# Attention with exact score maxima: the key tiles scored in another order, and a shared bank released one step earlier

### What is the reference?

```python
scores = jnp.einsum('bhid,bhjd->bhij', qh, kh)
pos = jnp.arange(l)
rel = jnp.clip(pos[None, :] - pos[:, None], -K, K) + K          # K = 64
bias_r = jnp.einsum('bhid,rd->bhir', qh, rel_pe)
bias = jnp.take_along_axis(bias_r, jnp.broadcast_to(rel[None, None], (b, h, l, l)), axis=-1)
attn = jax.nn.softmax(scores + bias, axis=-1)
out = jnp.einsum('bhij,bhjd->bhid', attn, vh)
```

### What does the change do?

The scores of a chunk are computed in a fixed order of tiles that begins with 5, 6, 7, 8 and puts the near tiles at pairs 2 (tile 0), 3 (tile 1), 4 (tile 2), 5 (tiles 3 and 4) and 10 (tile 31); the product with the values follows the same order. The six near adds of a chunk stay, over the same columns, at other places in VectorE's program: pairs 2 and 3 before the maxima of slots 30 and 31 of the chunk before, pairs 4, 5 and 10 before those of slots 2, 3 and 14 (four slots are a turn). VectorE's last step is cut in three: the addition of the quarters stays at the end of the chunk and gives the bank back (`sum_read`), the reciprocal and the division go to slots 1 and 2 of the next chunk. The reloads of two pieces of the keys wait for later scores, since their tiles are read later.

```diff
-    NEAR_SLOTS = (26, 27, 30, 23)
+    ORDER = (5, 6, 7, 8, 0, 9, 1, 10, 2, 11, 3, 4, 12, 13, 14, 15, 16, 17, 18, 19, 20, 31,
+             21, 22, 23, 24, 25, 26, 27, 28, 29, 30)
+    NEAR_SPANS = {2: [(0, 0, 192, 1, 64)], 3: [(0, 64, 320, 2, 0)], 4: [(0, 192, 448, 3, 0)],
+                  5: [(0, 320, 512, 4, 0), (1, 448, 512, 5, 0)], 10: [(1, 0, 64, 0, 192)]}
+    NEAR_PAIRS = tuple(NEAR_SPANS)
+    NEAR_SLOTS = {30: 2, 31: 3, 2: 4, 3: 5, 14: 10}
...
-        PIECES = ((0, 8, 3), (8, 16, 7), (16, 24, 11), (24, WIN_TILES, 15))
+        PIECES = ((0, 8, 5), (8, 16, 7), (16, 24, 12), (24, WIN_TILES, 15))
...
                 else:
-                    pe.wait_ge(normed, m + 2)
+                    pe.wait_ge(sum_read, m + 2)
...
-                cut = min(c + 1, TPC) * P
+                tile = ORDER[c]
+                cut = min(tile + 1, TPC) * P
                 out = scores[s % 2][:, c % 2, :]
-                mm = pe.matmul(out[:, 0:cut], keys[par][:, c * P:(c + 1) * P],
+                mm = pe.matmul(out[:, 0:cut], keys[par][:, tile * P:(tile + 1) * P],
                                queries[par][:, 0:cut], start=True, stop=True)
...
-                    mm = pe.matmul(out_ps[32 * i:32 * i + VW, :], values[par][:, 4 * q + i, :],
+                    mm = pe.matmul(out_ps[32 * i:32 * i + VW, :], values[par][:, ORDER[4 * q + i], :],
...
             def exp_pair(n, s):
-                if s in (0, 1, 2, PAIRS - 1):
-                    act.wait_ge(near_added, n * 4 + {0: 1, 1: 2, 2: 3, PAIRS - 1: 4}[s])
+                if s in NEAR_PAIRS:
+                    act.wait_ge(near_added, n * len(NEAR_PAIRS) + NEAR_PAIRS.index(s) + 1)
...
             def near_add(n, s):
-                spans = {0: [(0, 0, 192, 1, 64), (1, 64, 320, 2, 0)],
-                         1: [(0, 192, 448, 3, 0), (1, 320, 512, 4, 0)],
-                         2: [(0, 448, 512, 5, 0)],
-                         PAIRS - 1: [(1, 0, 64, 0, 192)]}[s]
                 dve.wait_ge(scores_ready, n * PAIRS + s + 1)
-                for tile, a, b, slab, u in spans:
+                for tile, a, b, slab, u in NEAR_SPANS[s]:
...
-            def finish(n):
-                h, c = place(n)
+            def add_quarters(n):
                 dve.wait_ge(out_summed, n + 2)
                 dve.wait_ge(normed, n + 1)
                 quarters = shared("sum", 0).rearrange("p (t i e) -> p t e i", i=4, e=P // 4)
-                dve.tensor_reduce(out_sum[:], quarters[:, :, 0:VW, :], AX.X, ALU.add).then_inc(norm_step, 1)
-                dve.wait_ge(norm_step, n * 2 + 1)
-                dve.reciprocal(inv_sum[:], out_sum[:, :, D:VW]).then_inc(norm_step, 1)
-                dve.wait_ge(norm_step, n * 2 + 2)
+                dve.tensor_reduce(out_sum[:], quarters[:, :, 0:VW, :], AX.X, ALU.add).then_inc(sum_read, 1)
+            def invert(n):
+                dve.wait_ge(sum_read, n + 2)
+                dve.reciprocal(inv_sum[:], out_sum[:, :, D:VW]).then_inc(inverted, 1)
+            def finish(n):
+                h, c = place(n)
+                dve.wait_ge(inverted, n + 1)
                 dve.tensor_tensor(attn[:, bass.ds(c * TPC, TPC), bass.ds(h * D, D)], out_sum[:, :, 0:D],
                                   inv_sum[:].to_broadcast([P, TPC, D]), ALU.mult).then_inc(normed, 1)
-            def chunk(n, par, ahead):
+            def chunk(n, par, ahead, before):
                 for slot in range(MAX_GROUPS):
                     k = LEAD + slot
-                    if slot == NEAR_SLOTS[3]:
-                        near_add(n, PAIRS - 1)
-                    if ahead and slot in NEAR_SLOTS[:3]:
-                        near_add(n + 1, NEAR_SLOTS.index(slot))
+                    if before and slot in (1, 2):
+                        (invert, finish)[slot - 1](n - 1)
+                    if slot in NEAR_SLOTS:
+                        if NEAR_SLOTS[slot] >= 4:
+                            near_add(n, NEAR_SLOTS[slot])
+                        elif ahead:
+                            near_add(n + 1, NEAR_SLOTS[slot])
...
-                finish(n)
+                add_quarters(n)
```

More of the change, by code:

```diff
@@ L320, in attend @@
         out_summed = sem("out_summed")
-        norm_step = sem("norm_step")
+        sum_read = sem("sum_read")
+        inverted = sem("inverted")
         normed = sem("normed")
@@ L513, in score @@
                     pe.wait_ge(exp_done, n * PAIRS + s + 1)
-                cut = min(c + 1, TPC) * P
+                tile = ORDER[c]
+                cut = min(tile + 1, TPC) * P
                 out = scores[s % 2][:, c % 2, :]
-                mm = pe.matmul(out[:, 0:cut], keys[par][:, c * P:(c + 1) * P],
+                mm = pe.matmul(out[:, 0:cut], keys[par][:, tile * P:(tile + 1) * P],
                                queries[par][:, 0:cut], start=True, stop=True)
                 if cut < CH:
-                    mm = pe.matmul(out[:, cut:CH], keys[par][:, (c + TILES) * P:(c + TILES + 1) * P],
+                    mm = pe.matmul(out[:, cut:CH], keys[par][:, (tile + TILES) * P:(tile + TILES + 1) * P],
                                    queries[par][:, cut:CH], start=True, stop=True)
@@ L590, in chunk @@
                     pe.wait_ge(max_placed, TOTAL)
-                    pe.wait_ge(normed, n + 1)
+                    pe.wait_ge(sum_read, n + 1)
                 sum_quadrants(n, par)
@@ L626, in _ @@
             act.sem_inc(exp_done, 2)
-            for semaphore in (out_copied, normed, out_summed, max_rows):
+            for semaphore in (out_copied, sum_read, normed, out_summed, max_rows):
                 act.sem_inc(semaphore, 1)
@@ L801, in _ @@
                 bank_max(1, 1, k, shared_ps[(MAX_GROUPS + k) % 3][:])
-            for s in range(3):
+            for s in NEAR_PAIRS[:2]:
                 near_add(0, s)
-            with dve.Fori(0, TOTAL // 2 - 1) as m:
+            for n in range(2):
+                chunk(n, n, 2, n > 0)
+            with dve.Fori(1, TOTAL // 2 - 1) as m:
                 for par in range(2):
-                    chunk(m * 2 + par, par, 2)
-            chunk(TOTAL - 2, 0, 1)
-            chunk(TOTAL - 1, 1, 0)
+                    chunk(m * 2 + par, par, 2, True)
+            chunk(TOTAL - 2, 0, 1, True)
+            chunk(TOTAL - 1, 1, 0, True)
+            invert(TOTAL - 1)
+            finish(TOTAL - 1)
 def layernorm_params(dve, pool, stats, mean, rstd, scratch, expo, step, first):
```

### What did one profiled run look like?

The page is one execution under the profiler, slowest core; times in us unless marked ns, Lnnn a source line. Parts: engine busy times, 40 slices in busy tenths (PEclk is TensorE's granted clock), DMA queues, the critical chain, the costliest instruction groups (busy, mean ns, idle before and its releaser), DMA issues. The chain is left out here.

```text
span 5557.4 us, 114988 instructions
## 1 busy us (share of the span) xinstructions
PE 5118.3 (92%) x33760; PEld 2655.6 (48%) x33760; DVE 4185.6 (75%) x8817; ACT 3111.0 (56%) x4539; POOL 997.1 (18%) x791
## 2 busy tenths in 40 slices
PE   7599999999999999999999999998599989899989
PEld 4233333333333333333333333334488867788866
DVE  6488888888888888888888888871477744677755
ACT  4266666666666666666666666670266532456521
POOL 0211111111111111111111111100233310233211
PEclk9599999999999999999999999995699999999999
DMA  6312212212122122121221211211200000000010
GB/s 203 76 49 55 54 48 54 52 52 54 49 55 54 48 54 54 49 54 48 54 54 48 55 48 48 52 40 33 95 1 0 0 17 0 17 0 0 1 38 23
DMA packets 199610, 248.32 MB, mean 45 GB/s; under 512 B 60575, under 2 KB 128485, under 8 KB 197733
## 3 DMA queue, kind: packets, MB, share of 16 engines
q1 hardware_dynamic: 194388, 226.76, 14.9%
q0 software_dynamic: 5136, 20.45, 1.9%
HBM read 210.72 MB, written 36.18 MB: 44 GB/s over the span
## 5 line engine op out<-in xcount | busy, mean ns | idle before, releaser
L765 DVE TENSOR_REDUCE group_max<-shared_ps 128x1 f32<-128x512 f32 x4096 | 2668.6, 686 | 536.6 <-PE shared_ps L490 430.6
L642 ACT ACTIVATE probs<-scores 128x1024 f32<-128x1024 f32 x2048 | 2012.0, 1021 | 995.7 <-PE scores L516 619.4
L490 PE MATMUL shared_ps<-keys,max_queries 96*128 96x512 bf16 x4096 | 1444.0, 385 | 10.8 <-issue 1.7
L516 PE MATMUL scores<-queries,keys 98*128 98x512 bf16 (+3 forms) x4096 | 1212.8, 370 | 92.6 <-ACT probs L642 91.5
L531 PE MATMUL out_ps<-probs,values 128*17 128x512 f32 x8192 | 1079.1, 599 | 0.4 <-ACT probs L642 0.4
L490 PEld LDWEIGHTS shared_ps<-keys,max_queries 96*128 96x128 bf16 x4096 | 395.2, 96 | 1149.2 <-DVE group_max L765 544.2
L231 POOL TENSOR_TENSOR near_window<-near_bias,one_f 128x1536 bf16<-128x1536 f32 x128 | 351.4, 2746 | 2909.1 <-DVE max_parts L759 2263.7
L516 PEld LDWEIGHTS scores<-queries,keys 98*128 98x128 bf16 x4096 | 359.0, 98 | 466.2 <-ACT probs L642 242.8
L542 PE MATMUL shared_ps<-block_q,block_table 96*128 96x32 bf16 x4096 | 271.6, 233 | 107.6 <-POOL block_q L427 80.7
L542 PEld LDWEIGHTS shared_ps<-block_q,block_table 96*128 96x128 bf16 x4096 | 231.3, 114 | 197.9 <-issue 148.6
L1191 POOL TENSOR_TENSOR norm<-norm,layer_expo 128x16 f32<-128x16 f32 x64 | 186.2, 2910 | 705.4 <-DVE norm L1577 705.4
(11 more groups left out here) (195 smaller groups left out, 5777.3 us busy)
## 6 DMA issues: line engine op xcount, KB each, us to landing
keys<-k_parts SPq DMA_DIRECT2D x384, 96.0 KB, 2.1
values<-v_wide SPq DMA_DIRECT2D x128, 272.0 KB, 2.7
keys<-k_parts SPq DMA_DIRECT2D x384, 64.0 KB, 2.0
keys<-k_parts SPq DMA_DIRECT2D x128, 132.0 KB, 2.4
k_parts<-part SPq DMA_DIRECT2D x96, 128.0 KB
queries<-q_parts SPq DMA_DIRECT2D x768, 16.0 KB, 1.7
max_queries<-q_parts SPq DMA_DIRECT2D x768, 16.0 KB, 1.7
keys<-k_parts SPq DMA_DIRECT2D x384, 32.0 KB, 1.9
```

The costliest lines, as they stand in the source:

```text
L490: mm = pe.matmul(bank, max_queries[par][:, t * P:(t + 1) * P], keys[par][0:ROWS, (t + TPC * g) * P:(t + TPC * (g + 1)) * P], start=True, s ...
L516: mm = pe.matmul(out[:, 0:cut], keys[par][:, c * P:(c + 1) * P], queries[par][:, 0:cut], start=True, stop=True)
L642: act.activation(probs[s % 4][:], scores[s % 2][:], ACT.Exp).then_inc(exp_done, 1)
L765: dve.tensor_reduce(group_max[par][:, k:k + 1], bank, AX.X, ALU.max).then_inc(max_read, 1)
```

### How fast was the old version?

| | before |
|---|---|
| median of 3 runs | 5559.55 us (5557.49 to 5559.81) |
| the profiled execution | 5559.1 us, span 5557.4 us |
| TensorE matmuls busy | 5118.3 us (92%) |
| VectorE busy | 4185.6 us (75%) |
| ScalarE busy | 3111.0 us (56%) |
| 1000 to 2000 us (attention): TensorE, VectorE, ScalarE busy | 963.20, 839.54, 653.58 us |
| granted TensorE clock there | 1.00 |
| maxima, L765 | 4096 of 686 ns, 2668.6 us |
| near adds, L741 | 768 of 334 ns, 234.2 us |

### Faster or slower?

Faster: a run takes 2.8% less time than it did.

| | before | after |
|---|---|---|
| median | 5559.68 us | 5406.70 us (5405.55 to 5408.19) |
| ratio | | 0.9724 (0.9707 to 0.9741) |
| span of the profiled execution | 5557.4 us | 5404.2 us |
| TensorE matmuls, VectorE, ScalarE busy, whole kernel | 5118.3, 4185.6, 3111.0 us | 5081.9, 4165.8, 3071.8 us |

The change takes 153 us away, and no engine is busy noticeably less. One run is left out of the ratios in this document, a run of the last experiment that took 6208.91 us at a granted clock of 0.77, where all others show 0.95 to 0.96. The first fence is the timeline of the kernel after, TensorE, and answers to the earlier trace rows and the bias row: first turn 2, then turns 7 and 0 of the chunks that correspond.

A forecast was written before the change was run, and what follows sets the result against it. TensorE was taken to set the attention's pace; of 1.53 us of waits a chunk, 0.4 stay and 1.13 are won, times 128 chunks 145 us, so 5559.55 - 145 gives about 5415 us, range 5370 to 5480.

The forecast's parts named there:

- The wait of 1.53 us: Turns 7 and 0: the part of their 8.86 us not explained by 7.33 us of quiet turns, quarters and bias block.
- 0.4 us were left standing: Turn 0: 0.4 of the 1.53 us stays, as reciprocal, division and three near adds now fall there.
- The first wait should go nearly whole: Turn 7: its wait behind the near adds of pairs 0 and 1 in turn 6 goes nearly whole.
- The 0.90 us read for that wait: Turn 7: its scores were said to wait 0.90 us for their buffer, behind the near adds in turn 6.
- Two waits: Turns 7 and 0: near adds in turn 6, and VectorE's last step holding up the next maxima, together make 1.53 us.
- The rival of the prediction: Chunk's end: VectorE becomes the limit and pairs 4, 5, 10 stall buffers, 0.5 us net a chunk, 5620 us; slower: 0.06.
- the second gain: Turn 0: only part of the last step's wait goes, as reciprocal and division leave the bank's path; no separate size.

The follow-up runs named there:

- the last experiment: The whole change, but with the shared bank free only after the division, against the changed kernel: 5466.61 us, ratio 0.9827.

### Why was the prediction right, and where it was not?

The main cause: TensorE sets the pace, and in the last and the first of the eight turns of each chunk (turns 7 and 0) it waited 1.27 us on average, for the exponentials of pairs of score tiles to which VectorE first adds a bias (the near adds) and for VectorE's maxima. The change moves both off TensorE's path: turns 7 and 0 together fall from 8.60 to 7.37 us, where two quiet turns, the turned quarters and one bias block make 7.33; turn 6 falls from 2.94 to 2.82, and turns 4 and 1 grow by 0.05 and 0.02. That is 1.28 us in each of the 119 chunks with bias blocks, 152 of the 153 us.

- **The time: right, its nearness in part luck.** Forecast were 1.13 us in each of 128 chunks, 145 us and 5415 us; measured were 1.28 us in each of 119, and 5406.7 us. Slips in the sum cancelled. The wait of 1.53 us was read from one pair of turns, and that was a costly one: turn 0 of the kernel before took 4.49 us in even chunks and 4.07 in odd ones, and the mean wait was 1.27. Of it 0.4 us were left standing in turn 0 for VectorE's added work, which is all that turn 0 lost on average (4.28 against 3.90); 0.04 are left in turns 7 and 0 together. The 0.12 us of turn 6 were not in the sum, and the nine chunks without bias blocks were counted in and won next to nothing.
- **"The first wait should go nearly whole": right in size, its reason incomplete.** The prediction put the wait in turn 7 down to the four adds in a row in turn 6, and expected it to go with none in turn 6 and one behind each pair in turn 7. It went: 0.85 of 0.89 us. But the prediction did not say why the adds at their new places would not stall their own buffers in the same way. They still delay the exponentials by 1.5 to 2.2 us, and ScalarE's waits that end with a near add rose from 367 to 707 us over the kernel. Fewer adds in a row are not the whole reason: a kernel with one add each for pairs 0 and 1, but still in turn 6, took 5444.2 us, and turn 7 kept 0.35 of the 0.85 us. What counts as well is the place: apart from that of tile 31, the adds now delay exponentials in turns 7, 0 and 1, which last 3.4 to 3.9 us because of the turned quarters and the bias blocks, so that the exponentials are done when TensorE wants their buffers.
- **The 0.90 us read for that wait is a weight load's.** The score matmuls behind it waited 0.41 us, those of the pair before 0.35; that turn 7 was 0.93 us longer than its work (4.36 against 3.43). The sum went by the length of the turns, so this did not enter it. Timeline of the kernel before:

```profile
2019.33 0.61 PE L516 MATMUL scores<-queries,keys 98*128 98x512 bf16 x2 [0.35 <-ACT probs L642]
...
2020.56 0.61 PE L516 MATMUL scores<-queries,keys 98*128 98x512 bf16 x2 [0.41 <-ACT probs L642]
```

- **The last chunks show where the new place is wrong.** The last nine chunks make no bias blocks, so turns 0 and 1 have no such room. In the changed kernel turn 7 wins 0.83 us there too (4.15 to 3.32), but turn 1 rises from 2.82 to 3.71 us, and nearly nothing is won. With the near tiles a turn earlier turn 1 stays at 2.82 there, and a chunk takes 24.12 us instead of 24.66. The timeline of such a turn 1 in the changed kernel (3410.97 to 3414.92; TensorE waits once for a maximum and its weight loads twice for exponentials):

```profile
3410.97 1.05 PE L540 MATMUL out_ps<-probs,values 128*17 128x512 f32 x8
...
3411.90 3.82 ACT L651 ACTIVATE probs<-scores 128x1024 f32<-128x1024 f32 x4 [2.15 <-DVE scores L746]
...
3412.36 0.39 PE L498 MATMUL shared_ps<-keys,max_queries 96*128 96x512 bf16 x1 [0.34 <-DVE group_max L770]
...
3412.98 0.12 PEld L525 LDWEIGHTS scores<-queries,keys 98*128 98x128 bf16 x2 [0.53 <-ACT probs L651]
...
3413.95 0.11 PEld L525 LDWEIGHTS scores<-queries,keys 98*128 98x128 bf16 x2 [0.51 <-ACT probs L651]
...
3414.92 1.05 PE L540 MATMUL out_ps<-probs,values 128*17 128x512 f32 x8
```

- **Two waits added up as if they were independent: wrong.** The prediction took the near adds and the last step as two chains and added up their waits. The new order of tiles alone won 39 us, the divided last step alone 45, both 153; 69 us come only together. With the order alone turns 6 and 7 won all that they win in the whole change, but turn 0 grew from 4.28 to 4.61 us: the near adds at the end of turn 7 made VectorE start the last step later (in an even chunk 0.92 us after turn 0 began instead of 0.66), and the whole last step (addition, reciprocal, division, with gaps) still stood ahead of the next maxima. In the old order the divided last step was worth 45 us, in the new one 114. The rival of the prediction, VectorE as the limit around the chunk's end and stalls from the pairs that newly carry an add, was thus in part real: the first half where the order changed alone, the second in the chunks without bias blocks. It is the divided last step that keeps the first from being paid.
- **Reciprocal and division against the bank.** The prediction put the second gain down to reciprocal and division leaving the bank's path. With the new order and the bank given back early, but reciprocal and division still ahead of the maxima, the kernel took 5517.7 us, within the noise of the 5520.4 without the early release; with them moved and the bank given back late it took 5466.6; with both 5406.7. So the move is worth 54 us by itself, the release 3, and both together 114: the release pays only once the division comes late, because TensorE writes the third bank of the chunk before the division is done. In the kernel with the late bank that write waited 0.49 us for the division. In the old order of tiles the divided last step won 0.59 us in even chunks and 0.17 in odd ones; there, over half of its gain goes with a gap at the turn of VectorE's loop (last section), not with reciprocal and division. The Trainium skill, page "TensorE: Matmul & The Clock Gate", section "Architectural detail: the array is 16× 32×32, not 1× 128×128", states that VectorE's queue is strictly first in, first out. The trace agrees: with the new order and the last step whole, the bank of the first maximum was written by 1996.45 us, and the maximum started at 1997.41, behind the division (1996.85 and 0.23).

### What carries over to other kernels?

A wait isn't removed only by making it shorter. Place a late operand where the engine that sets the pace has other work to do, and judge by that engine's waits, not by those of the engine in between. Before a move is priced, list what stands in the program order of the engine that receives the work; here the divided last step was worth 45 us in the old order of tiles and 114 in the new. Read a wait over all copies of a loop body, not from one: here even and odd chunks differed by 0.42 us in turn 0.

### What did the hardware show that was not expected?

The clock fell behind short waits. In the kernel with the new order of tiles and the last step whole, TensorE idled 0.41 and 0.28 us in turn 0, and behind it, in 18 of 57 even chunks, the granted clock fell: 0.62 over the 4.5 us that follow, maximum matmuls of 0.61 us instead of 0.38, a turn of 5.4 us instead of 3.81. That is 29 of the 114 us that separate this kernel from the whole change. In the kernel before, whose turn 0 of even chunks took 4.49 us instead of 4.75, the granted clock of the attention is 1.00 throughout. The Trainium skill, page "TensorE: Matmul & The Clock Gate", section "A second HAM failure mode: psum-queue depth-cycling", states that a kernel that cycles through PSUM banks can lose its clock by many small idle times between groups of matmuls. The trace agrees in kind: the engine was busy 4.24 of the 5.00 us before the fall, and its two waits were waits for maximum banks. Why the clock fell in 18 of these chunks and not in the other 39, whose turns are alike, stays open.

VectorE also showed a gap of 0.33 us at the turn of its loop, whose body holds an even and an odd chunk: ahead of the first maximum of even chunks, whose bank had been written well before. It stands in the three kernels whose loop body ended with operations that wait for each other (the kernel before and both with the new order and the whole last step); in the kernel after, whose body ends with the addition of the quarters, 0.06 us are left. That the waits expose the loop's turn was not tried by itself.
